# Slot loop of a routed feed-forward: the weighting of a slot's rows moved ahead of a later tanh on ScalarE, and the last slot taken in two halves of 256 columns

## The diff under test

Two parts. On ScalarE the weighting of slot s-2 is issued ahead of the tanh of slot s and the copy of the turned hidden columns of slot s-1, where it stood behind both; at the end of the loop slot 20 is likewise weighted before slot 21's hidden columns are copied. The last slot's up product, its product on VectorE, its turn and the copy of its turned columns are each made in two halves of 256 columns, over two PSUM banks, with a semaphore count for each; the down product waits for a half's columns before the tiles that need them. The tanh and the silu of the last slot stay whole.

```diff
+            def last_hid_columns():
+                for half in range(2):
+                    tiles = slice(half * T // 2, (half + 1) * T // 2)
+                    act.wait_ge(s_ht, NS + half)
+                    act.activation(hid_t[:, (NS - 1) % 2, tiles], ps[:, 4 + half, tiles], ACT.Copy).then_inc(s_htc, 1)
...
             for s in range(NS - 1):
+                if s >= 2:
+                    weigh_outputs(s - 2)
                 gate_tanh(s)
                 if s:
                     hid_columns(s - 1)
-                if s >= 2:
-                    weigh_outputs(s - 2)
+            weigh_outputs(NS - 3)
             hid_columns(NS - 2)
-            weigh_outputs(NS - 3)
             gate_tanh(NS - 1)
             weigh_outputs(NS - 2)
-            hid_columns(NS - 1)
+            last_hid_columns()
             weigh_outputs(NS - 1)
...
+            def last_up(e):
+                s = NS - 1
+                for half in range(2):
+                    pe.wait_ge(s_hid, s - 1 + half)
+                    for k in range(HK):
+                        mm = pe.matmul(ps[:, 2 + half, half * I // 2:(half + 1) * I // 2], xgt[:, s % 2, k * P:(k + 1) * P],
+                                       weights_of(e, W3_AT + k * I + half * I // 2, I // 2), start=(k == 0), stop=(k == HK - 1))
+                    mm.then_inc(s_up, 1)
+
+            def last_turn_hid():
+                s = NS - 1
+                for half in range(2):
+                    pe.wait_ge(s_hid, NS + half)
+                    pe.wait_ge(s_htc, s - 1 + half)
+                    for it in range(half * IT // 2, (half + 1) * IT // 2):
+                        mm = pe.transpose(ps[:, 4 + half, it * P:(it + 1) * P], hid[:, s % 2, it * P:(it + 1) * P], ident[:])
+                    mm.then_inc(s_ht, 1)
+
+            def last_down(e):
+                s = NS - 1
+                pe.wait_ge(s_yo, s)
+                for it in range(IT):
+                    pe.wait_ge(s_htc, NS + 2 * it // IT)
+                    mm = pe.matmul(ps[:, 7, s % 2 * H:(s % 2 + 1) * H], hid_t[:, s % 2, it * P:(it + 1) * P],
+                                   weights_of(e, W2_AT + it * H, H),
+                                   start=(it == 0), stop=(it == IT - 1))
+                mm.then_inc(s_down, 1)
...
-                project(s, e, 2, W3_AT, s_hid, s_up)
+                if s < NS - 1:
+                    project(s, e, 2, W3_AT, s_hid, s_up)
+                else:
+                    last_up(e)
...
-            turn_hid(NS - 1)
-            down(NS - 1, before)
+            last_turn_hid()
+            last_down(before)
...
+            def last_hidden():
+                s = NS - 1
+                dve.wait_ge(s_gt, s + 1)
+                dve.scalar_tensor_tensor(g_tanh[:, s % 2], g_tanh[:, s % 2], 1.0, ps[:, s % 2], ALU.add,
+                                         ALU.mult).then_inc(s_gs, 1)
+                dve.wait_ge(s_gs, s + 1)
+                dve.wait_ge(s_ht, s - 1)
+                for half in range(2):
+                    cols = slice(half * I // 2, (half + 1) * I // 2)
+                    dve.wait_ge(s_up, NS + half)
+                    dve.scalar_tensor_tensor(hid[:, s % 2, cols], g_tanh[:, s % 2, cols], 0.5, ps[:, 2 + half, cols], ALU.mult,
+                                             ALU.mult).then_inc(s_hid, 1)
```

More of the change, by code:

```diff
@@ L1439, in _ @@
             mark_weights()
-            for s in range(NS):
-                if s + 1 < NS:
-                    slot_columns(s + 1)
+            for s in range(NS - 1):
+                slot_columns(s + 1)
                 hidden(s)
@@ L1445, in _ @@
                     sum_slot_weights()
+            last_hidden()
 def kernel(x, ctx_1024, L0_xattn_in_proj_w, L0_xattn_conv_w, L0_xattn_conv_b, L0_xattn_x_proj_w, L0_xattn_dt_proj_w,
```

## What the kernel has to compute

```python
def ffn(hidden_states, w_gate, w1, w3, w2):
    x = hidden_states.reshape(-1, H)              # 1024 x 256
    logits = 30.0 * tanh(x @ w_gate / 30.0)
    probs = softmax(logits)
    _, idx = top_k(probs, 2)
    weights = probs * one_hot(idx, 8).sum(-2)
    out = zeros_like(x)
    for e in range(8):
        h = silu(x @ w1[e]) * (x @ w3[e])         # 1024 x 512
        out = out + h @ w2[e] * weights[:, e:e + 1]
    return out

x = x + ssm(ctx_1024, layernorm(x))
x = x + ffn(layernorm(x))
```

## Baseline

| what | value |
|---|---|
| time, median of 3 runs | 319.69 us (318.32 to 320.89) |
| profiled execution: its own time | 320.36 us |
| profiled execution: span | 318.6 us |
| mean granted clock of TensorE | 0.928 |
| busy TensorE / VectorE / ScalarE / GpSimd | 85% / 60% / 44% / 54% |

### One profiled run, no edit

One profiled execution on the slowest core, in us unless ns is written; L12 is line 12 of the kernel. 1 busy time (PEld: TensorE's weight loads), 2 busy tenths in 40 slices (PEclk: granted clock), 3 DMA queues, 4 the chain that ended last, 5 costly groups with the idle time before them and its releaser, 6 DMA issues.

```text
span 318.6 us, 3190 instructions
## 1 busy us (share of the span) xinstructions
PE 270.4 (85%) x933; PEld 141.3 (44%) x933; DVE 191.0 (60%) x298; ACT 139.1 (44%) x230; POOL 173.3 (54%) x145
## 2 busy tenths in 40 slices
PE   7997698877688998999005999999999999999971
PEld 2433133322233454556002565665655656656640
DVE  1559999999989999999785242232322422323310
ACT  1259669999448756565500112213113122132220
POOL 8239538889997979882005033443516544535131
PEclk9999879999699999799655899999999999999997
DMA  6300799000050000100893003232263242322322
GB/s 226 104 0 0 269 377 343 4 0 0 0 196 1 2 0 0 66 3 1 221 371 83 1 7 61 33 49 51 33 165 50 52 66 35 47 52 33 35 19 30
DMA packets 18160, 24.59 MB, mean 77 GB/s; under 512 B 2152, under 2 KB 13168, under 8 KB 18128
## 3 DMA queue, kind: packets, MB, share of 16 engines
q1 hardware_dynamic: 12128, 17.03, 15.9%
q0 software_dynamic: 4416, 6.03, 12.2%
q10 hardware_dynamic: 1600, 1.33, 1.2%
HBM read 19.02 MB, written 6.42 MB: 80 GB/s over the span
## 4 chain that ended last, share of the span: by engine, by line
PE 53%; DVE 15%; POOL 10%; issue 8%; ACT 6%; DMA 5%; POOLq 1%; ACTq 0%; DVEq 0%
PE ps L1063 24%; PE ps L1083 11%; POOL prod L515 7%; PE ps L921 5%; DMA out<-c_rows,index 3%; DVE ps L1223 3%; ACT w_all L691 3%; PE ps L836 3%; PE ps L1075 3%; DVE w_all L1234 2%; DMA channel<-in_channel_rows 2%; PE ps L877 2%; DVE ctx_pad L1234 1%; DVE tapw L1234 1%; PE ps L1051 1%
## 5 line engine op out<-in xcount | busy, mean ns | idle before, releaser
L1063 PE MATMUL ps<-w_all,c_rows 128*128 (+1 forms) x184 | 89.6, 611 | 0.9 <-DVE c_rows L1423 0.8
L921 PE MATMUL ps<-prod,ident 128*128 128x512 f32 x128 | 65.2, 634 | 2.5 <-POOL prod L515 2.5
L1423 DVE COPY c_rows<-ps 128x256 f32<-128x256 f32 x23 | 9.8, 425 | 90.5 <-PE ps L1051 90.5
L791 ACT ACTIVATE prod<-ps 128x512 f32<-128x512 f32 x23 | 13.7, 597 | 111.0 <-PE ps L1063 111.0
L564 POOL DMA_INDIRECT out<-c_rows,index x15 | 23.7, 1579 | 45.8 <-ACT c_rows L805 27.5
L691 ACT ACTIVATE w_all<-delta,neg_a 128x510 f32<-128x510 f32 x64 | 42.4, 711 | 9.3 <-DVE tapw L1234 4.3
L1063 PEld LDWEIGHTS ps<-w_all,c_rows 128*128 128x128 f32 x184 | 34.2, 196 | 26.6 <-issue 25.5
L1083 PE MATMUL ps<-w_all,c_rows 128*128 (+1 forms) x184 | 43.6, 380 | 0.8 <-ACT c_rows L797 0.8
L515 POOL TENSOR_TENSOR prod<-w_all,c_rows 128x1024 f32<-128x1024 f32 x16 | 37.5, 2354 | 7.6 <-DVE w_all L1234 5.5
L1223 DVE TENSOR_TENSOR ps<-du,ps 128x1024 f32<-128x1024 f32 x32 | 38.7, 1209 | 1.1 <-PE ps L877 0.8
L542 POOL DMA_INDIRECT xg<-normed_rows,index x23 | 23.1, 1003 | 27.1 <-DVE index L1371 20.4
(11 more groups left out here) (219 smaller groups left out, 324.7 us busy)
## 6 DMA issues: line engine op xcount, KB each, us to landing
w_all<-in_w SPq DMA_DIRECT2D x24, 512.0 KB, 7.9
xs<-in_x ACTq DMA_DIRECT2D x2, 512.0 KB, 7.6
sum_rows<-xs SPq DMA_DIRECT2D x2, 512.0 KB, 5.4
normed_rows<-u SPq DMA_DIRECT2D x2, 512.0 KB, 4.8
u<-in_conv_w_t SPq DMA_DIRECT2D x1, 512.0 KB, 5.1
xg<-normed_rows,index POOLq DMA_INDIRECT x23, 2.8
ctx_pad<-in_ctx_t ACTq DMA_DIRECT2D x1, 256.0 KB, 3.6
ctx_pad<-in_ctx_t SPq DMA_DIRECT2D x1, 256.0 KB, 5.9
```

The costliest lines, as they stand in the source:

```text
L791: act.activation(g_tanh[:, s % 2], ps[:, s % 2], ACT.Tanh, scale=0.5).then_inc(s_gt, 1)
L921: mm = pe.matmul(ps[:, et], ident[:], prod[:, et, j], start=False, stop=final and j == 1, skip_group_check=True)
L1063: mm = pe.matmul(ps[:, bank + s % 2], xgt[:, s % 2, k * P:(k + 1) * P], weights_of(e, at + k * I, I), start=(k == 0), stop=(k == HK - 1))
```

## Forecast, written ahead of the run

The prediction took TensorE to bound the loop and, of two chains side by side at the end, the adds to set the end. Adds 1.3 us sooner gave 319.69 - 1.3 = 318.4 us, range 317.1 to 319.6.

## On the chip

The kernel now needs 0.59% less time.

The changed kernel takes 318.26 us (median of 22 runs) against 319.82 us of the kernel before (22 runs): 1.56 us less by the medians. The ratio is 0.9941, 95% interval 0.9925 to 0.9957. Applied to 319.82 us, the ratio is 1.9 us (1.4 to 2.4 us). The times of one kernel come in groups some 1.2 us apart (most of them 319.3 to 320.1 or 320.9 to 321.1 us before, 316.9 to 317.1 or 317.9 to 318.7 us after), so medians alone blur the size; from the lowest time to the lowest it is 1.46 us (318.32 and 316.86). The profiled execution of the changed kernel has a span of 316.2 us and its own time of 318.00 us, at a mean granted clock of 0.934.

The account below looks back on a forecast made before the run.

Parts of the forecast that it names:

- The middle of the loop: Slot loop: TensorE stays the bound, and the 0.47 us weighting fits into ScalarE's wait for the gate product.
- The adds were forecast some 3 us earlier: Slot loop, GpSimd: adds issued some 3 us earlier, the only change expected there.
- The feared way to lose: Slots 8 to 12: late adds hold the weighting before the tanh; TensorE slips perhaps 2 us, time 320.5 us.
- The compute chain: Last slot: with the halves, down can start at about 308.0 instead of 309.42, 1.4 us sooner.
- half a product: Last slot, from 307.25: the second half of the product remains, about 0.35 us.
- the two turns of the second half: Last slot: half of the turns remains before down can start, about 0.35 us, an estimate.
- the sizing of the chain of adds: End: weighting near 301.25, adds near 302.4, 306.95 and 311.55 instead of 312.81; gain 1.3 us.
- The 1.12 us: End, slot 20: time from weighting start (302.52) to its add (303.64), kept for the new order.
- two other readings: End: the last add before issued about 0.3 us after its data were ready; last weighting after ready at about 311.1.
- The prediction said the adds: End after the change: last weighting ready at about 311.1, last add at 311.55, so adds still set the end.

## Afterwards

### Why the prediction was right, and where its steps missed

**The main cause.** The kernel got 0.6% faster (318.26 against 319.82 us, ratio 0.9941 with an interval of 0.9925 to 0.9957) because two chains of almost the same length end the kernel, and the change shortened both. One is the last slot's compute: product, turn, copy, down, weighting. The other is the adds to DRAM on GpSimd, each of which waits until the one before has landed, 4.24 to 4.60 us apart. From the start of slot 20's down product (down(20) from here on) to the issue of the last add it took 12.94 and 13.49 us in two profiles of the kernel before, and 11.50 us after. With the new ScalarE order alone the stretch was 12.88 us and the ratio 0.9983 (0.9958 to 1.0008); with the halves alone 13.00 us and 1.0001 (0.9979 to 1.0023). Neither is a measurable gain (the first interval still allows 0.4%), and both together are: that is what two chains in parallel look like. The fastest execution of each kernel says the same: 318.32 us before, 318.35 with the order alone, 318.74 with the halves alone, 316.86 with both.

**The middle of the loop was forecast to stay as it is, and did.** The weighting fits into ScalarE's wait for the gate product: the tanh's idle time of 111.0 us split into 46.8 us before the tanh and 66.1 us before the weighting, all of it ended by TensorE, and the slots follow each other every 5.82 us in both kernels. The adds were forecast some 3 us earlier, and slot 18's was issued 2.7 us earlier, counted from the start of slot 20's down product. The feared way to lose, a weighting held by a late add in front of a tanh, did not appear: even behind the copy of the sums, where an add waited 7.07 us, each tanh began 1.24 us after the weighting's end, as in every other slot.

**The compute chain was forecast 1.4 us shorter, and got 1.38 us shorter.** The last weighting began 12.13 us after the start of down(20) before and 10.75 us after. The parts were slightly off: half a product took 0.42 us where 0.35 was taken, as half the columns cost more than half of 0.69 us, and the two turns of the second half 0.44 us where 0.35 was estimated. From the start of the second half's product to the start of down it was 0.84 us where the prediction took 0.70 and rounded it up to 0.75; that product began 0.05 us sooner after slot 20's down product than the whole one before.

**The step that missed is the sizing of the chain of adds.** The prediction took 1.12 us from the start of a weighting to its add and 4.57 and 4.60 us from add to add, and concluded that the adds still set the end, 12.2 us after down(20) (311.55 - 299.32), for a gain of 1.3 us. Measured were 0.75 us (300.86 to 301.61) and 4.39 and 4.43 us, which puts the last add at 11.50 us. The 1.12 us were no pure cost of the hand-over: 0.75 us of them were, and for the rest that add was itself kept back by slot 19's, issued at 299.11 and landed 3.8 us later. The same term spoilt two other readings: the data of the last add before would have let it go at 311.45 + 0.75 = 312.20, so the chain of adds held it for 0.6 us and not 0.3, and the last weighting after the change was to start at 310.05 by the prediction's own 1.4 us, so that its add could follow at 310.8 and not at 311.1. And the gaps were those of one execution. The same kernel profiled again showed 4.60 and then 4.24 us. So the size of the gain by the profiles is 1.4 us (12.94 - 11.50) or 2.0 us (13.49 - 11.50), depending on which execution of the kernel before is taken; the medians say 1.56 us, the ratio 1.9 us (1.4 to 2.4), and the prediction 1.3 us, just below that interval. That the forecast time of 318.4 us came within 0.14 us of the measured 318.26 is therefore partly luck: it was counted from a median of 3 executions, 319.69 us, where 22 gave 319.82 us, and the gain was taken too small.

**Which chain ends the kernel now.** The prediction said the adds. In the profile after it is the weighting, by 0.08 us: it began at 309.68 and the transfer landed at 309.60, and an add follows either by 0.75 us. Yet with the last down product cut to one of four tiles, and so the last weighting 1.3 us earlier, the last add was still issued 11.66 us after down(20), behind a transfer of 3.85 us where the changed kernel's took 3.60. So both chains end within about 0.1 us of each other, and a further gain here would again need both shortened.

**The transfer.** An add moves 128 rows of 1 KB. The last few of each profile took 3.49 to 3.85 us from issue to landing, of which GpSimd's part is 1.55 us, and then 0.75 us to the next issue where the next add waits for it. The Trainium skill, page "DMA: Bandwidth & Descriptors", section "Anatomy of one DMA — SWDGE (gpsimd) path", puts a transfer of this path at about 2.0 us fixed plus its bytes at 436 GB/s; an estimate by that page is 2.3 us for 128 KB. Counted from issue, the traces show 1.2 to 1.6 us more than that. What is left of 3.49 to 3.85 us beside the 1.55 us on GpSimd is 1.9 to 2.3 us, so they would agree only if the page's figure starts where GpSimd is done, which no run here shows.

**What stays open.** Why one add lands in 3.49 us and the next in 3.85 us was not tried; slot 18's, just ahead of the stretch, even took 5.3 and 4.6 us in the two profiles of the kernel before. Nor do the profiles before and after alone prove the size of the gain: 0.4 us of the 2.4 us between their spans comes from ahead of down(20), where nothing was changed.

### What to carry to other kernels

When the end of a kernel has a serial row of small transfers beside a serial row of compute, measure both from one common event; if they are within a few tenths of a microsecond, shortening either gives little or nothing, and only both together give the gain. An engine that waits elsewhere in the loop can still set the end, through the time at which it hands work to the serial row: here the place of a 0.47 us instruction two slots before the end was needed for the gain. Take the gap of such transfers from several executions, since it varied between 4.24 and 4.60 us.

### What the runs showed of the hardware

The first products of the slot loop begin at half clock (0.50) after a stretch in which TensorE was nearly idle (0.90 us busy from 165 to 170 us in the profile before). The time of slot 0's two products was 6.73, 6.71 and 6.61 us in three profiles and 5.07 to 5.35 us in five, with the granted clock rising from 0.50 to 1.00 inside them at different moments. That alone moves a span by up to 1.6 us, as much as the whole change. The three are those of the kernels without the halves and the five those with them; whether that is chance is open. It did not make the gain: the three kernels with halves and an old order in at least one place had the short products too (5.35, 5.25 and 5.11 us), and ratios of 1.0001, 1.0019 and 1.0019. The Trainium skill, page "TensorE: Matmul & The Clock Gate", section "Part 1: The HAM clock gate (the "warmup" mystery)", says that the same kernel can show different numbers of slow matmuls from run to run. The profiles here do not show that within one kernel (6.73 and 6.71 us in the two of the kernel before), but its timed runs had mean granted clocks from 0.922 to 0.948. So differences of this size are read from a stretch with one common start, or from many timed runs, and not from two spans: the spans with an old order in one place, 316.7 and 316.4 us, lie beside the 316.2 us of the changed kernel, and their ratios show no gain.
